# Routed experts on rows sorted by expert, in 48 one-expert tiles, instead of every expert on every token

### Which function is being tuned?

```python
x = x + attention(layernorm(x))            # 16 heads, differential attention
h = layernorm(x)                           # 2048 tokens of 256
scores = sigmoid(h @ router_weight.T)      # 16 experts
# the two best of four groups of four by scores + e_bias, and in them the two best experts
topk_indices = _get_topk_indices(scores, e_bias)
topk_weights = scores[topk_indices] / (sum over the two + 1e-20)
combine = zeros(T, 16); combine[t, topk_indices] += topk_weights
h1 = einsum('th,ehi->tei', h, w_up)        # w_up (16, 256, 128)
a = relu2(h1) * combine[:, :, None]        # relu2(x) = relu(x)**2
routed = einsum('tei,eih->th', a, w_down)  # w_down (16, 128, 256)
shared = relu2(h @ shared_up) @ shared_down   # shared_up (256, 512)
out = x + routed + shared
```

### Which lines change?

In the four batches `experts` keeps the shared expert, the mix and the routing. The normed rows of all batches stay in a buffer. For every token and each of its two choices, the number of earlier tokens with that expert is computed (matmuls of a triangle and of ones against the one-hot choices) and gives a place in the expert's region of a memory buffer; GpSimd writes the rows there with 32 indirect DMAs of 128 rows. Behind each region 128 rows of zeros are stored. Tables tell for each of 48 tiles of 128 rows its expert and its first row. A loop then takes tile after tile: load the rows, turn them, up, relu, square, turn, down, copy, store in tile order. Results are fetched by token with 32 indirect reads, multiplied by the token's weight, added to x and stored.

The core of the diff; buffers, semaphores and constants are left out, and part of what only moved:

```diff
-            def load_weight(b, e):
-                sp.wait_ge(M.weighted, NE * b + e + 1)
-                sp.dma_start(M.weight[:, e % 4, :],
-                             S.comb[e:e + 1, bass.ds(b * T, T)].rearrange("o t -> (o t)").partition_broadcast(P)
-                             ).then_inc(weight_loaded[e % 4], 16)
...
+            sp.wait_ge(M.padding_ready, 1)
+            sp.dma_start(S.sorted[NE * REGION:NE * REGION + P, :], M.padding[:, :]).then_inc(M.tails_stored, 16)
+            sp.wait_ge(M.tails_known, 1)
+            with sp.Fori(0, NE) as e:
+                tail = sp.value_load(M.tail_i[0:1, bass.ds(e, 1)], min_val=0, max_val=NE * REGION - P)
+                sp.dma_start(S.sorted[bass.ds(tail, P), :], M.padding[:, :]).then_inc(M.tails_stored, 16)
+            sp.wait_ge(M.tiles_known, 1)
+            sp.wait_ge(M.tails_stored, 16 * (NE + 1))
+            sp.wait_ge(M.scattered, 16 * 2 * B * TB)
+            def load_tile(k, j, first=False):
+                if not first:
+                    sp.wait_ge(M.tile_turned, k - BUFS + 1)
+                at = sp.value_load(M.row_table[0:1, bass.ds(k, 1)], min_val=0, max_val=NE * REGION)
+                sp.dma_start(M.rows[:, j, :], S.sorted[bass.ds(at, P), :]).then_inc(tile_loaded[j], 16)
+            def store_y(k, j):
+                sp.wait_ge(M.y_copied, k + 1)
+                sp.dma_start(S.results[bass.ds(k * P, P), :], M.y[:, j, :]).then_inc(y_stored[j], 16)
+            for j in range(BUFS):
+                load_tile(j, j, first=True)
+            for k in range(BUFS, 2 * BUFS):
+                load_tile(k, k % BUFS)
+                if k >= BEHIND:
+                    store_y(k - BEHIND, (k - BEHIND) % BUFS)
+            with sp.Fori(2, TILES // BUFS) as r:
+                for j in range(BUFS):
+                    load_tile(r * BUFS + j, j)
+                    store_y(r * BUFS + j - BEHIND, (j - BEHIND) % BUFS)
+            for k in range(TILES - BEHIND, TILES):
+                store_y(k, k % BUFS)
...
-            def weigh(b, n):
-                e = n - NS
-                k = NX * b + n
-                pool.wait_ge(M.relu_done, k + 1 + 2)
-                pool.wait_ge(weight_loaded[e % 4], 16 * ((NE // 4) * b + e // 4 + 1))
-                pool.wait_ge(M.low_done, k + 1)
-                pool.tensor_tensor(M.act[:, n % 2, :], M.relu[:, n % 2, :], M.weight[:, e % 4, :],
-                                   ALU.mult).then_inc(M.weighted, 1)
...
+            def scatter(b):
+                pool.wait_ge(M.placed, b + 1)
+                for c in range(2):
+                    for t in range(TB):
+                        at = c * TB + t
+                        pool.indirect_dma_start(
+                            out=S.sorted[:, :], out_offset=bass.IndirectOffsetOnAxis(M.place_i[:, b, at:at + 1], 0),
+                            in_=K.rows[:, b * TB + t, 0:RW], in_offset=None).then_inc(M.scattered, 16)
...
+            def fetch_results(b):
+                if b >= 2:
+                    pool.wait_ge(M.combined, 2 * TB * (b - 1))
+                for t in range(TB):
+                    for c in range(2):
+                        at = c * TB + t
+                        pool.indirect_dma_start(
+                            out=M.results[:, b % 2, t, c * E:(c + 1) * E], out_offset=None, in_=S.results[:, :],
+                            in_offset=bass.IndirectOffsetOnAxis(M.result_i[:, b, at:at + 1], 0)
+                            ).then_inc(results_loaded[b], 16)
+            pool.wait_ge(M.results_placed, 1)
+            for j in range(BUFS):
+                pool.wait_ge(y_stored[j], 16 * (TILES // BUFS))
+            for b in range(B):
+                fetch_results(b)
...
+            def x_high(k, j, alone=False):
+                act.wait_ge(M.tile_turned, k + 1)
+                if not alone:
+                    act.wait_ge(M.tile_up, k - 1)
+                act.copy(M.xT_h[:, j % 2, :], M.ps_t[j % 2][:, 0:E]).then_inc(M.tile_high, 1)
+            def tile_relu(k, j, alone=False):
+                act.wait_ge(M.tile_up, k + 1)
+                if not alone:
+                    act.wait_ge(M.tile_squared, k - 1)
+                act.activation(M.tile_relu[:, j % 2, :], M.ps_h[j % 2][:, 0:P], ACT.Relu).then_inc(M.tile_relud, 1)
+            def act_high(k, j, alone=False):
+                act.wait_ge(M.act_turned, k + 1)
+                if not alone:
+                    act.wait_ge(M.tile_down, k - 1)
+                act.copy(M.aT_h[:, j % 2, :], M.ps_x[j % 2][:, 0:P]).then_inc(M.act_high, 1)
+            def copy_y(k, j, uses):
+                act.wait_ge(M.tile_down, k + 1)
+                if not (isinstance(uses, int) and uses == 0):
+                    act.wait_ge(y_stored[j], 16 * uses)
+                act.copy(M.y[:, j, :], M.ps_o[j % 2][:, 0:E]).then_inc(M.y_copied, 1)
+            def step(r, j, first=False, last=False):
+                k = r * BUFS + j
+                if not (first and j == 0):
+                    copy_y(k - 1, (j - 1) % BUFS, r if j else r - 1)
+                act_high(k, j, alone=first and j < 2)
+                if not (last and j == BUFS - 1):
+                    tile_relu(k + 1, j + 1, alone=first and j < 1)
+                if not (last and j >= BUFS - 2):
+                    x_high(k + 2, j + 2)
...
+            def place(b):
+                dve.wait_ge(M.ranked, b + 1)
+                link(dve.tensor_tensor(M.place[:, :, :], rank_view(),
+                                       M.region_f[:, :].unsqueeze(1).to_broadcast([P, TB, NE]), ALU.add))
+                link(dve.tensor_tensor(M.picked[:, :, :, :], M.hot[:, b], both(M.place[:, :, :]), ALU.mult))
+                link(dve.tensor_reduce(M.place_f[:, b].rearrange("p c t -> p (c t)"),
+                                       by_choice(M.picked[:, :, :, :]), AX.X, ALU.add))
+                dve.tensor_copy(M.place_i[:, b, :], M.place_f[:, b].rearrange("p c t -> p (c t)")
+                                ).then_inc(M.placed, 1)
...
+            for b in range(B):
+                nxt = b + 1 < B
+                if nxt:
+                    heads_low(dve, D, K, M, b + 1)
+                low(b, 0)
+                groups(b)
+                low(b, 1)
+                if nxt:
+                    add_rows(dve, D, K, M, b + 1)
+                    row_stats(dve, D, K, M, b + 1)
+                choose(b)
+                if nxt:
+                    norm_rows(dve, D, K, M, b + 1)
+                low(b, 2)
+                weigh(b)
+                place(b)
+                if nxt:
+                    rows_low(dve, D, K, M, b + 1)
+                if b + 1 == B:
+                    dve.wait_ge(M.consts_made, 7)
+                    tables()
+                low(b, 3)
+                if b + 2 < B:
+                    mean_square(dve, D, K, M, b + 2)
+                    head_scale(dve, D, K, M, b + 2)
+                    norm_heads(dve, D, K, M, b + 2)
+                add_shared(b)
...
+            def x_low(k, j):
+                dve.wait_ge(M.tile_high, k + 1)
+                dve.tensor_tensor(M.xT_l[:, j % 2, :], M.ps_t[j % 2][:, 0:E], M.xT_h[:, j % 2, :].bitcast(F32),
+                                  ALU.subtract).then_inc(M.tile_low, 1)
+            def tile_square(k, j, alone=False):
+                dve.wait_ge(M.tile_relud, k + 1)
+                if not alone:
+                    dve.wait_ge(M.act_turned, k - 1)
+                dve.tensor_tensor(M.tile_act[:, j % 2, :], M.tile_relu[:, j % 2, :], M.tile_relu[:, j % 2, :],
+                                  ALU.mult).then_inc(M.tile_squared, 1)
+            def act_low(k, j):
+                dve.wait_ge(M.act_high, k + 1)
+                dve.tensor_tensor(M.aT_l[:, j % 2, :], M.ps_x[j % 2][:, 0:P], M.aT_h[:, j % 2, :].bitcast(F32),
+                                  ALU.subtract).then_inc(M.act_low, 1)
+            def step(r, j, first=False, last=False):
+                k = r * BUFS + j
+                act_low(k, j)
+                if not (last and j == BUFS - 1):
+                    tile_square(k + 1, j + 1, alone=first and j < 1)
+                if not (last and j >= BUFS - 2):
+                    x_low(k + 2, j + 2)
...
+            def combine(b):
+                dve.wait_ge(results_loaded[b], 16 * 2 * TB)
+                if b == 0:
+                    dve.wait_ge(M.shared_added, 2 * B)
+                for c in range(2):
+                    if c:
+                        dve.wait_ge(M.combined, 2 * TB * b + TB)
+                    for t in range(TB):
+                        row = entry(K.x_sb, b * TB + t)
+                        dve.scalar_tensor_tensor(row, M.results[:, b % 2, t, c * E:(c + 1) * E],
+                                                 M.weight[:, b, c, t:t + 1], row, ALU.mult, ALU.add
+                                                 ).then_inc(M.combined, 1)
...
+            for b in range(B):
+                nxt = b + 1 < B
```

(181 more changed lines are left out.)

533 lines of the change are left out of this document (255 added, 278 removed).

### What did one profiled run look like?

One profiled execution on the slowest core, in us unless ns is written; L12 is line 12 of the kernel. 1 busy time (PEld: TensorE's weight loads), 2 busy tenths in 40 slices (PEclk: granted clock), 3 DMA queues, 4 the chain that ended last, 5 costly groups with the idle time before them and its releaser, 6 DMA issues. The chain is left out here.

```text
span 753.6 us, 13182 instructions
## 1 busy us (share of the span) xinstructions
PE 639.3 (85%) x4122; PEld 388.4 (52%) x4123; DVE 485.4 (64%) x829; ACT 357.7 (47%) x543; POOL 283.5 (38%) x437
## 2 busy tenths in 40 slices
PE   3999888898898888999997876789798879897996
PEld 2874333333333333344443454666676657675774
DVE  5748556566566565677765326677677768676764
ACT  3542456555556565566665532234433434343342
POOL 6000344444435444444443343334333433242442
PEclk9995669889889898899996869899999999999999
DMA  9682772222222222222221101611232114211430
GB/s 316 252 294 59 252 273 79 69 88 65 78 65 89 77 79 69 67 65 65 64 65 30 58 1 30 99 57 41 53 104 64 36 44 102 64 42 32 124 98 29
DMA packets 47684, 68.51 MB, mean 91 GB/s; under 512 B 4817, under 2 KB 27873, under 8 KB 47649
## 3 DMA queue, kind: packets, MB, share of 16 engines
q1 hardware_dynamic: 45984, 67.02, 29.6%
q10 hardware_dynamic: 1664, 1.07, 0.5%
HBM read 46.31 MB, written 21.23 MB: 90 GB/s over the span
## 5 line engine op out<-in xcount | busy, mean ns | idle before, releaser
L860 DVE TENSOR_REDUCE attend_neg_max<-ps_a 128x2 f32<-128x1024 f32 (+3 forms) x256 | 204.1, 821 | 123.7 <-PE ps_a L953 122.7
L727 POOL TENSOR_SCALAR_AFFINE_SELECT attend_probs<-attend_probs 128x512 f32<-128x512 f32 x128 | 80.2, 639 | 198.9 <-ACT attend_probs L791 103.1
L1185 POOL TENSOR_TENSOR experts_act<-experts_relu,experts_weight 128x512 f32<-128x512 f32 x64 | 85.9, 1342 | 147.8 <-ACT experts_relu L1251 126.7
L791 ACT ACTIVATE attend_probs<-ps_a 128x1024 f32<-128x1024 f32 x128 | 125.5, 1022 | 17.4 <-PE ps_a L938 16.9
L1125 DVE TENSOR_TENSOR qk_ring<-experts_act,qk_ring 128x512 fp32r<-128x512 f32 x76 | 85.6, 1127 | 69.1 <-ACT qk_ring L1257 66.6
L949 PE MATMUL ps_a<-qk_ring 32*128 32x384 f32 (+3 forms) x512 | 100.6, 432 | 20.2 <-ACT attend_probs L791 17.9
L1251 ACT ACTIVATE experts_relu<-experts_ps_h 128x512 f32<-128x512 f32 x80 | 47.8, 597 | 141.4 <-PE experts_ps_h L89 141.4
L979 PE MATMUL attend_ps_pv<-attend_probs,v_ring 128*17 128x512 f32 (+3 forms) x1024 | 106.7, 492 | 2.4 <-POOL attend_probs L727 2.4
L938 PE MATMUL ps_a<-qk_ring 32*128 32x384 f32 (+3 forms) x512 | 97.1, 424 | 6.8 <-issue 4.6
L938 PEld LDWEIGHTS ps_a<-qk_ring 32*128 32x128 f32 x512 | 47.6, 207 | 93.3 <-issue 58.3
L87 PE MATMUL experts_ps_o<-qk_ring,ffn_h 128*128 128x512 f32 x160 | 70.3, 439 | 17.7 <-DVE qk_ring L1125 17.1
(11 more groups left out here) (174 smaller groups left out, 878.9 us busy)
## 6 DMA issues: line engine op xcount, KB each, us to landing
qk_ring<-qk_halves SPq DMA_DIRECT2D x32, 512.0 KB, 3.3
experts_weight<-comb_rows SPq DMA_DIRECT2D x64, 256.0 KB, 3.3
qk_halves<-ffn_h SPq DMA_DIRECT2D x16, 512.0 KB, 5.8
qk_halves<-project_pads SPq DMA_DIRECT2D x8, 512.0 KB, 12.7
qk_halves<-ffn_l SPq DMA_DIRECT2D x16, 256.0 KB, 5.2
values<-v_stage SPq DMA_DIRECT2D x4, 544.0 KB, 6.8
v_ring<-values SPq DMA_DIRECT2D x32, 68.0 KB, 1.8
attend_weights<-in_L_ffn_w_up_dram SPq DMA_DIRECT2D x16, 128.0 KB, 2.1
```

The costliest lines, as they stand in the source:

```text
L727: pool.affine_select(out=view, in_=view, pattern=[[0, SH], [1, P]], compare_op=ALU.is_ge, fill=0.0, base=0, channel_multiplier=-1).then_in ...
L791: act.activation(M.probs[:, u], ps, ACT.Exp).then_inc(M.exp_done, 1)
L860: ins = dve.tensor_reduce(M.neg_max[:, j % 2, tile, s:s + 2], ps[:, :, col:col + (tile + 1) * P], AX.X, ALU.max, negate=True)
L1185: pool.tensor_tensor(M.act[:, n % 2, :], M.relu[:, n % 2, :], M.weight[:, e % 4, :], ALU.mult).then_inc(M.weighted, 1)
```

### What were the times without the change?

| what | value |
|---|---|
| median of 3 runs | 753.14 us (752.65 to 758.26) |
| the profiled execution's own time | 755.35 us |
| its span in the profile | 753.6 us |
| mean granted TensorE clock (share of full speed) | 0.907 |
| busy over the span | TensorE 639.3 us (85%), VectorE 485.4 (64%), ScalarE 357.7 (47%), GpSimd 283.5 (38%) |
| DMA moved | 68.51 MB, mean 91 GB/s |
| relu of a unit, ScalarE, 128x512 | x80, mean 597 ns |
| high half of turned heads, ScalarE, 128x512, 540 to 620 us | x2, mean 588 ns |
| low half of turned heads, VectorE, 128x512, 540 to 620 us | x2, mean 678 ns |
| low half of a unit, VectorE, 128x512 | x76, mean 1127 ns |
| weight times relu, GpSimd, 128x512 | x64, mean 1342 ns |

### What happened to the run time?

New time over old: 1.116, so slower.

The changed kernel took 842.09 us (median of 4 runs, 841.49 to 844.65) against 754.16 us before (median of 4, 752.65 to 758.26): a ratio of 1.116, 95% interval 1.111 to 1.122. It is slower by 88 us.

What follows compares the result with a forecast made beforehand. TensorE was taken to set the old pace, VectorE that of the new batches, then serial phases: from 440 us, batches to 578, scatters and loads to 591, tiles 139 plus 7, reads 35, last 8: 780 us, range 735 to 840.

Steps and rivals of the forecast that it cites:

- The direction, slower: Whole kernel: slower by over 1% was given 0.7, within 1% 0.1, faster by over 1% 0.2.
- Four batches and tables: From 440 us: three batches of about 36 us and a shorter last one with the tables make 138 us, to 578.
- VectorE becomes the limit, about 36 us a batch with waits: In the batches: routing chain 13.6 us, some ten new operations of about 0.25, mix and shared 18; TensorE only some 18.
- Zeros, last scatters and first loads: After the tables at 578 us: last scatters, padding writes and first tile loads end near 591.
- Tiles and their last store: 48 serial tiles of 2.9 us make 139, to 730, plus 7 for filling and the last store.
- The round trip that was named: In each tile: up, relu, copy, subtraction and next up wait for each other on three engines, about 2.1 us.
- Result reads, additions and stores: At the end: 32 indirect reads on GpSimd at 1.1 us make 35, last additions and stores 8.
- The way to the other side that was named: In the tiles: register reads hide in waits, a tile takes 2.1 us, 38 less, 742; with 0.8 us result reads, 732.

### Why was the prediction wrong?

**The main cause.** The change made the kernel slower by 88 us (842.1 against 754.2) because it replaced work that shared its time with the batches by phases that follow one another. With the whole routed part left out, the kernel took 604.7 us. So the 64 expert units on all tokens had cost 150 us beyond the batches, since mix, routing and shared expert ran beside them, while sorted rows cost 237 us: about 33 for zeros and first loads, 160 for 48 tiles at 3.28 us, and 52 for the result reads and what follows (the remaining 8 of 245 are the batches' own end, which the kernel without the routed part also has). TensorE has nothing to do in most of the 33 and in all of the 52 us. With the tiles made cheaper in every way that was tried (40 instead of 48, fixed experts in place of the table reads, a granted clock of 1.00 after the first tiles, the zeros stored early) the kernel took 755.4 us, level with before.

The direction, slower, was forecast, and for this reason: serial phases in place of TensorE's stream. The size was not: 26 us more were forecast, 88 were measured, and 842 lies just above the range of 735 to 840. Term by term, the forecast end of 780 and the 840.8 us of the profile differ by 61:

- **Four batches and tables, 138 us forecast, 163 measured (440 to 603.3 us).** This is the largest miss. The step that failed is "VectorE becomes the limit, about 36 us a batch with waits", and after three of these 30 us for the last batch with the tables. VectorE began the places of a batch's rows at 479.7, 521.6 and 563.0 us. Measured from one to the next, the first three batches took 39.7, 41.9 and 41.4 us, and from there it was 40.3 to the end of the tables, 7.7 of them for the tables. In a middle batch VectorE was busy for 24.5 of 40 us. It stood still 2.95, 4.50, 3.24 and 4.29 us at four hand-overs, to ScalarE three times and to TensorE once. Read from the trace, and not changed by any run, the limit is the chain over the engines: heads normed, turned, split, projected, added, then the same for rows, with TensorE at a mean clock of 0.80 while it was fed in pieces. Busy times added per engine cannot see that. That the scatters in GpSimd's queue cause it was tested: without them a batch took 41.8 us. From the other side, the sum let the expert units take 176 of the last 314 us away with them, and 150 went.
- **Zeros, last scatters and first loads, 13 us forecast after the tables, 25 measured.** The loop of 16 stores at addresses read from a table had no price of its own in the sum. It took 1.70 us in most turns, 27 us in all; with the zeros stored early the kernel was 17 us faster, the rest being hidden by the last scatters.
- **Tiles and their last store, 146 us forecast, 163 measured.** 48 x 2.9 stood against 48 x 3.28. The step that failed is the clock: the sum took TensorE's matmuls at full clock, 1.4 us a tile, and the granted clock in the loop was 0.50 from its first tile to its last, where the twelve instructions took 2.6 us. The round trip that was named (up, relu, copy, subtraction, next up) was put at 2.1 us; the parts given for it add up to only 1.7 (six matmuls 0.7, relu and copy 0.3 each, subtraction 0.34). Without register reads and at half clock a tile took 2.91 us, in a ring of turning, copy, subtraction and up. Two more matmuls a tile brought the clock to 1.00 and the tile, with the reads, to 2.90 us; with the reads gone as well it was 2.21. So at the clock that the sum assumed its terms were nearly right: 2.1 and 0.8 forecast, 2.21 and 0.69 measured, though with two matmuls added to each tile. At the clock that was granted the round trip was too low and the reads, at 0.37 us, too high, which brought the total nearer than its reasons.
- **Result reads, additions and stores, 43 us forecast, 49 measured.** The mechanism was right and the size slightly off: 1.25 us a read instead of 1.1.

The way to the other side that was named, a tile of 2.1 us because the reads hide, was nearly reached (2.21), but only by taking out the reads and raising the clock. That made the tiles 68 us shorter together with eight fewer of them, from 154 to 86 us between first and last turn. Even so the kernel was not faster, since the batches took 25 us more than the sum gave them and the result reads stayed.

What stays open: how much of the batches' 163 us could be had back by another order of the hand-overs, how much of it is TensorE's clock there (0.67 to 0.80 in stretches of 40 us; no run raised it before the end of the last batch), and what the loop would take at full clock with nothing added.

### What carries over to other kernels?

Before leaving out arithmetic, ask what ran beside it: if the other work then has to stand alone, the gain is the old time less that of the other work alone (here 150 us, where an estimate of the 64 units' matmuls alone is 177 us of TensorE: 64 x 12 of 0.23 us, the distance of their starts in the kernel before), and any sorting, padding and fetching has to fit into that. Work that is cut into small tiles should be priced at the clock that its own stream of work is granted, and by the round trip from engine to engine at that clock, not by matmuls at full clock; a cost that hides at one clock (here the table reads, 0.37 us) can show at the other (0.69). Price every loop whose addresses come from a table by its turns: here sixteen short stores took 27 us and thirty-two reads 40, together as much as twenty of the 48 tiles.

### What did the runs show of the hardware?

- **The clock fell under a stream of small matmuls with hardly a gap.** In the tile loop TensorE was busy 141.9 of 161 us (88%) by the profile and was granted 0.50 throughout. The kernel before had the same busy share in a stretch made up mostly of 512-column matmuls (69.9 of 80 us) and was granted 0.98. Without the register reads the loop was busy 48.8 of 50 us, still at 0.50. When the time before it had been filled with matmuls, the clock was 1.00 at its start, 0.79 in its first 10 us and 0.50 after them. With two 512-column matmuls added to each tile it stayed at 1.00, at 113.4 busy of 145 us; without the filling it rose in the loop, by stretches of 10 us from 0.60 over 0.88 to 1.00. The Trainium skill, "TensorE: Matmul & The Clock Gate", Part 1, says that the default state is throttled and that activity releases the throttle. The release agrees with the filled gap (0.83 at 590 to 600 us, 1.00 from 600 us on). That a loop as busy as this one is throttled is not what one would read from it; the measurement decides.
- **128 columns were hardly faster than 256.** float32r matmuls with 128 columns started 0.11 us apart at full clock and 0.21 at half. Those with 256 columns started 0.12 and 0.21 us apart. A tile of half the columns saved 0.01 us per matmul or nothing.
- **An indirect transfer of 128 rows of 1 KB held GpSimd for 0.95 us, and the next began 0.30 us later.** The 2.8 us to landing were paid once, at the end. The Trainium skill, "DMA: Bandwidth & Descriptors", Anatomy of one DMA, calls descriptor generation "small, variable" and puts most of the fixed cost into completion. For a row of such transfers it was the other way: the 40 us of the reads are 32 times the time in GpSimd's queue.
- **Two register reads on TensorE cost 0.37 us a tile at half clock and 0.69 at full clock.** The read itself shows 0.30 us in the trace of the changed kernel (median of 96, 0.30 to 0.55). A loop turn of one read and one store on SyncE took 1.70 us.
